# A recurrent layer times a mixture of experts: gates from one guarded divisor, and the state update ahead of match-and-replace

**Trace summary.** One profiled execution on the slowest core, in us unless ns is written; L12 is line 12 of the kernel. 1 busy time (PEld: TensorE's weight loads), 2 busy tenths in 40 slices (PEclk: granted clock), 3 DMA queues, 4 the chain that ended last, 5 costly groups with the idle time before them and its releaser, 6 DMA issues.

```text
span 297.0 us, 9640 instructions; the slowest of 8 cores (292.3 to 297.0 us)
## 1 busy us (share of the span) xinstructions
PE 267.3 (90%) x2800; PEld 255.6 (86%) x2800; DVE 252.6 (85%) x1174; ACT 183.9 (62%) x682; POOL 208.0 (70%) x478
## 2 busy tenths in 40 slices
PE   6389999999999999999999999999999898999920
PEld 6378999999999999989999899989998898999820
DVE  0798566889999989998999989998989998888995
ACT  1325567666767676667777676767666676665420
POOL 3045362486868876798769785997679987877683
PEclk9685799999999999999999999999999999999995
DMA  3899700000000000000000000000000000000000
GB/s 90 245 302 319 264 2 3 1 2 3 1 11 3 11 2 11 2 10 4 1 12 2 10 3 12 1 11 3 10 3 11 2 2 11 12 7 7 8 1 18
DMA packets 4658, 10.67 MB, mean 36 GB/s; under 512 B 1664, under 2 KB 3328, under 8 KB 3712
## 3 DMA queue, kind: packets, MB, share of 16 engines
q1 hardware_dynamic: 4176, 9.44, 10.3%
q10 hardware_dynamic: 432, 0.63, 0.8%
HBM read 9.02 MB, written 1.05 MB: 34 GB/s over the span
## 4 chain that ended last, share of the span: by engine, by line
PE 55%; DVE 31%; issue 6%; POOL 3%; DMA 2%; ACT 1%; DVEq 0%; POOLq 0%
PE e_bank L1227 17%; PE chain_bank L1193 10%; DVE prod L855 5%; PE chain_bank L1207 4%; PE t_bank L1112 3%; DVE total L915 3%; PE factor_bank L1170 3%; DVE acc L921 3%; PE power_bank L1156 3%; PE factor_bank L1164 3%; DMA x_all<-x_rows 2%; PE power_bank L1145 2%; DVE state_vr L844 2%; PE chain_bank L1201 2%; DVE stats L781 2%
## 5 line engine op out<-in xcount | busy, mean ns | idle before, releaser
L1227 PE MATMUL e_bank<-w_hi,xt_lo 128*128 128x256 f16 x256 | 68.6, 274 | 0.0
L408 POOL TENSOR_TENSOR pair<-prod 128x256 f32<-128x256 f32 x62 | 46.8, 755 | 27.1 <-DVE prod L855 27.1
L1227 PE MATMUL e_bank<-w_lo,xt_hi 128*128 128x256 f16 x256 | 65.1, 273 | 0.0
L1227 PE MATMUL e_bank<-w_hi,xt_hi 128*128 128x256 f16 x256 | 64.8, 276 | 0.0
L376 POOL TENSOR_TENSOR xt_lo<-xt,xt_hi 128x256 f16<-128x256 f32 x64 | 42.8, 669 | 26.2 <-ACT xt L574 24.1
L568 ACT ACTIVATE xt_hi<-t_bank 128x256 f16<-128x256 f32 x64 | 24.5, 383 | 46.5 <-PE t_bank L1112 46.5
L1193 PE MATMUL chain_bank<-state_vr,xt 128*128 128x80 f32 x256 | 44.9, 272 | 6.6 <-DVE state_vr L844 5.5
L1193 PEld LDWEIGHTS chain_bank<-state_vr,xt 128*128 128x128 f32 x256 | 38.8, 195 | 11.0 <-DVE state_vr L844 10.6
L855 DVE TENSOR_TENSOR prod<-z_raw,gate 128x512 f32<-128x512 f32 x62 | 43.3, 700 | 0.1
L555 ACT ACTIVATE xs<-x_all,shift,root 128x256 f32<-128x256 f32 x64 | 37.9, 596 | 2.0 <-DVE shift L740 1.5
L562 ACT ACTIVATE z_raw<-e_bank 128x512 f32<-128x512 f32 x64 | 37.6, 588 | 0.6 <-PE e_bank L1227 0.5
(11 more groups left out here) (117 smaller groups left out, 850.0 us busy)
## 6 DMA issues: line engine op xcount, KB each, us to landing
x_all<-x_rows SPq DMA_DIRECT2D x7, 1024.0 KB, 16.6
x_all<-x_rows SPq DMA_DIRECT2D x1, 768.0 KB, 4.5
out_rows<-z_sum SPq DMA_DIRECT2D x12, 64.0 KB, 1.7
w_raw<-experts ACTq DMA_DIRECT2D x1, 512.0 KB, 7.7
x_all<-x_rows SPq DMA_DIRECT2D x1, 256.0 KB, 7.1
out_rows<-z_sum SPq DMA_DIRECT2D x8, 32.0 KB, 1.5
state_raw<-state_t ACTq DMA_DIRECT2D x1, 80.0 KB, 7.1
bias_eta<-bias ACTq DMA_DIRECT2D x1, 24.5 KB, 4.6
```

The lines of the kernel that those rows point to most:

```text
L408: nc.gpsimd.tensor_tensor(pair[:, j % 3].rearrange("p e c -> p (e c)"), prod[:, j % 3, 0:half].rearrange("p e c -> p (e c)"), prod[:, j % ...
L1227: ins = nc.tensor.matmul(bank[:, own, :], x, w[:, own, :], start=(piece == 0), stop=(piece == PIECES - 1), skip_group_check=True)
```

**Timings so far.**

| | before |
|---|---|
| median of 3 runs | 298.9 us (298.15 to 299.37) |
| the profiled execution | 298.83 us |
| its span on the slowest core (all cores) | 297.0 us (292.3 to 297.0) |
| PE busy | 267.3 us (90%) |
| DVE busy | 252.6 us (85%) |
| POOL busy | 208.0 us (70%) |
| ACT busy | 183.9 us (62%) |
| chain that ended last, by engine | PE 55%, DVE 31%, issue 6%, POOL 3%, DMA 2% |

**Computes.**

```python
xn = _layernorm(x)                                   # x: 8 x 1024 x 256
# first factor: a linear state, updated after each of 1024 steps
def step(W, inp):
    xt, vt = inp
    y = xt @ W.T
    err = y - vt
    return W - eta * scale * (err.T @ xt), y
# second factor: 16 experts, the 6 best of each token
logits = xn @ router_w.T + router_b
probs = softmax(logits)
top_p, top_i = top_k(probs, 6)
top_p = top_p / (sum(top_p) + EPS)                   # EPS = 1e-10
gate = zeros(tokens, 16).at[tokens, top_i].add(top_p)
acc = maximum(sum(gate), EPS)
out = sum over e of (xn @ expert_w[e]) * gate[:, e]
out = out / acc + EPS * sum(top_p)
result = x + s * silu(out)
```

**Patch.** The chosen exponentials and all exponentials become the two halves of one tile, and one reduction makes both sums. The gate's factor is now one over `max(chosen sum, EPS * denominator)`, in place of one over the denominator times one over `max(chosen sum / denominator, EPS)`. One over the denominator is still computed, for the term `0.5 * EPS * chosen sum / denominator`, which is now the last routing operation, after the gates. The state update now stands in one place for every iteration, behind the gate factor's reciprocal and ahead of the match-and-replace operations; in iterations without routing it stood ahead of those already, and in routed iterations behind the second reciprocal. Between the choice and the gates a group had nine small VectorE operations (two sums, denominator, its reciprocal, total, guarded total, EPS term, its reciprocal, factor); it now has six, of which the EPS term comes after the gates.

```diff
         top = sb("top", [P, CHUNKS, 8])
         shift_l = sb("shift_l", [P, G_RING, GROUP, EXPERTS])
-        ex = sb("ex", [P, G_RING, GROUP, EXPERTS])
+        sel_ex = sb("sel_ex", [P, G_RING, 2, GROUP, EXPERTS])
         rest = sb("rest", [P, G_RING, GROUP, EXPERTS + 2])
-        sel = sb("sel", [P, G_RING, GROUP, EXPERTS])
+        sel, ex = sel_ex[:, :, 0], sel_ex[:, :, 1]
         sel_u = sb("sel_u", [P, G_RING, GROUP, EXPERTS])
-        ex_sum = sb("ex_sum", [P, G_RING, GROUP])
-        sel_sum = sb("sel_sum", [P, G_RING, GROUP])
+        sums = sb("sums", [P, G_RING, 2, GROUP])
         denom = sb("denom", [P, G_RING, GROUP])
+        bound = sb("bound", [P, G_RING, GROUP])
+        factor = sb("factor", [P, G_RING, GROUP])
         rdenom = sb("rdenom", [P, G_RING, GROUP])
-        total = sb("total", [P, G_RING, GROUP])
-        acc = sb("acc", [P, G_RING, GROUP])
-        racc = sb("racc", [P, G_RING, GROUP])
-        factor = sb("factor", [P, G_RING, GROUP])
         eps_term = sb("eps_term", [P, CHUNKS])
         gate = sb("gate", [P, CHUNKS, EXPERTS])
 
...
-        ROUTE, GUESS, NEWTON = 9, 5, 4 * NEWTON_STEPS
+        ROUTE, GUESS, NEWTON = 6, 5, 4 * NEWTON_STEPS
...
             def exponent(g):
                 act.wait_ge(shifted_l, g + 1)
                 if g >= G_RING:
-                    act.wait_ge(route[g % G_RING], ROUTE * (g // G_RING - 1) + 3)
+                    act.wait_ge(route[g % G_RING], ROUTE * (g // G_RING - 1) + 2)
                 nc.scalar.activation(ex[:, g % G_RING, 0:size(g)], shift_l[:, g % G_RING, 0:size(g)], ACT.Exp).then_inc(ex_ready, 1)
 
             def tanh(g):
...
             def both_sums(g):
+
                 r, n = g % G_RING, size(g)
                 dve.wait_ge(route[g % G_RING], ROUTE * (g // G_RING) + 1)
-                nc.vector.tensor_reduce(sel_sum[:, r, 0:n], sel[:, r, 0:n], AX.X, ALU.add).then_inc(route[g % G_RING], 1)
-                nc.vector.tensor_reduce(ex_sum[:, r, 0:n], ex[:, r, 0:n], AX.X, ALU.add).then_inc(route[g % G_RING], 1)
+                nc.vector.tensor_reduce(sums[:, r, :, 0:n], sel_ex[:, r, :, 0:n], AX.X, ALU.add).then_inc(route[g % G_RING], 1)
 
             def denominator(g):
+
+                r, n = g % G_RING, size(g)
+                dve.wait_ge(route[g % G_RING], ROUTE * (g // G_RING) + 2)
+                nc.vector.scalar_tensor_tensor(out=denom[:, r, 0:n], in0=sums[:, r, 1, 0:n], scalar=EPS,
+                                               in1=sums[:, r, 0, 0:n], op0=ALU.mult, op1=ALU.add).then_inc(route[g % G_RING], 1)
+
+            def guarded_divisor(g):
+
                 r, n = g % G_RING, size(g)
                 dve.wait_ge(route[g % G_RING], ROUTE * (g // G_RING) + 3)
-                nc.vector.scalar_tensor_tensor(out=denom[:, r, 0:n], in0=ex_sum[:, r, 0:n], scalar=EPS,
-                                               in1=sel_sum[:, r, 0:n], op0=ALU.mult, op1=ALU.add).then_inc(route[g % G_RING], 1)
+                nc.vector.scalar_tensor_tensor(out=bound[:, r, 0:n], in0=denom[:, r, 0:n], scalar=EPS,
+                                               in1=sums[:, r, 0, 0:n], op0=ALU.mult, op1=ALU.max).then_inc(route[g % G_RING], 1)
+
+            def gate_factor(g):
+                r, n = g % G_RING, size(g)
+                dve.wait_ge(route[g % G_RING], ROUTE * (g // G_RING) + 4)
+                nc.vector.reciprocal(factor[:, r, 0:n], bound[:, r, 0:n]).then_inc(route[g % G_RING], 1)
 
             def one_over_denominator(g):
                 r, n = g % G_RING, size(g)
-                dve.wait_ge(route[g % G_RING], ROUTE * (g // G_RING) + 4)
                 nc.vector.reciprocal(rdenom[:, r, 0:n], denom[:, r, 0:n]).then_inc(route[g % G_RING], 1)
 
             def weights_total(g):
                 r, n = g % G_RING, size(g)
-                dve.wait_ge(route[g % G_RING], ROUTE * (g // G_RING) + 5)
-                nc.vector.tensor_tensor(total[:, r, 0:n], sel_sum[:, r, 0:n], rdenom[:, r, 0:n],
-                                        ALU.mult).then_inc(route[g % G_RING], 1)
-
-            def guarded_total(g):
-                r, n = g % G_RING, size(g)
                 dve.wait_ge(route[g % G_RING], ROUTE * (g // G_RING) + 6)
-                nc.vector.tensor_scalar(acc[:, r, 0:n], total[:, r, 0:n], EPS, None, ALU.max).then_inc(route[g % G_RING], 1)
-                nc.vector.tensor_scalar(eps_term[:, of(g)], total[:, r, 0:n], 0.5 * EPS, None,
-                                        ALU.mult).then_inc(eps_ready, 1)
-
-            def one_over_total(g):
-                r, n = g % G_RING, size(g)
-                dve.wait_ge(route[g % G_RING], ROUTE * (g // G_RING) + 7)
-                nc.vector.reciprocal(racc[:, r, 0:n], acc[:, r, 0:n]).then_inc(route[g % G_RING], 1)
-
-            def gate_factor(g):
-                r, n = g % G_RING, size(g)
-                dve.wait_ge(route[g % G_RING], ROUTE * (g // G_RING) + 8)
-                nc.vector.tensor_tensor(factor[:, r, 0:n], rdenom[:, r, 0:n], racc[:, r, 0:n],
-                                        ALU.mult).then_inc(route[g % G_RING], 1)
+                nc.vector.scalar_tensor_tensor(out=eps_term[:, of(g)], in0=sums[:, r, 0, 0:n], scalar=0.5 * EPS,
+                                               in1=rdenom[:, r, 0:n], op0=ALU.mult, op1=ALU.mult).then_inc(eps_ready, 1)
 
             def gates(g):
                 r, n = g % G_RING, size(g)
-                dve.wait_ge(route[g % G_RING], ROUTE * (g // G_RING) + 9)
+                dve.wait_ge(route[g % G_RING], ROUTE * (g // G_RING) + 5)
                 dve.wait_ge(sel_scaled, g + 1)
                 nc.vector.tensor_tensor(gate[:, of(g), :], sel_u[:, r, 0:n],
                                         factor[:, r, 0:n].unsqueeze(2).broadcast_to([P, n, EXPERTS]),
...
                 for j in fresh:
                     statistics(j)
                 for g in routed:
-                    one_over_denominator(g)
+                    guarded_divisor(g)
                 for j in fresh:
                     mean_and_variance(j)
                 for g in routed:
-                    weights_total(g)
+                    gate_factor(g)
                 for j in fresh:
                     if j + 1 == NORM_GROUPS[NORM_GROUP_OF[j]][1]:
                         guesses(NORM_GROUP_OF[j])
-                for g in routed:
-                    guarded_total(g)
-                if not routed:
-                    update(k)
+                update(k)
                 for g in group_after(k, MARKED):
                     for j in range(*GROUP_SPANS[g]):
                         replace(j)
                 for g in routed:
-                    one_over_total(g)
-                if routed:
-                    update(k)
-                for g in routed:
-                    gate_factor(g)
+                    one_over_denominator(g)
                 for j in range(CHUNKS):
                     if SUM_ITER[j] == k:
                         sum_experts(j)
                 for g in routed:
                     gates(g)
+                    weights_total(g)
 
 
             choose(G60)
...
             fourth_factor(CHUNKS - 1)
             denominator(G60)
             residual(CHUNKS - 1)
+            guarded_divisor(G60)
+            top_logits(CHUNKS - 1)
+            gate_factor(G60)
+            mark(G62)
             one_over_denominator(G60)
-            weights_total(G60)
-            top_logits(CHUNKS - 1)
-            guarded_total(G60)
-            mark(G62)
-            one_over_total(G60)
             replace(CHUNKS - 2)
             replace(CHUNKS - 1)
-            gate_factor(G60)
+            gates(G60)
             choose(G62)
-            gates(G60)
+            weights_total(G60)
             both_sums(G62)
             gate_experts(CHUNKS - 4)
             denominator(G62)
             sum_experts(CHUNKS - 5)
+            guarded_divisor(G62)
+            silu(G56)
+            gate_factor(G62)
             one_over_denominator(G62)
-            silu(G56)
+            sum_experts(CHUNKS - 4)
+            gates(G62)
             weights_total(G62)
-            guarded_total(G62)
-            sum_experts(CHUNKS - 4)
-            one_over_total(G62)
-            gate_factor(G62)
-            gates(G62)
             gate_experts(CHUNKS - 2)
             silu(G58)
             gate_experts(CHUNKS - 1)
```

**Outcome.** Run time went down by 2.6%.

The changed kernel takes 291.1 us (median of 4 runs, 290.85 to 291.29) against 298.7 us: a ratio of 0.974, with a 95% interval of 0.972 to 0.977. Ratios here compare fast executions alone; a few runs were in a slower state.

The account below looks back on a forecast made before the run. TensorE and VectorE were taken to set the pace in turns, VectorE's routing chain delaying the state update. Some 7 us from groups of four and 2 us from groups of two made about 9 us: 290 us, between 284.5 and 295.5.

Parts of the forecast that it names:

- the term of the routed iteration: In routed iterations, the 0.43 us by which they exceed the 3.75 us of an iteration without routing would go.
- the term that failed: In the iteration behind the routed one, the 0.40 us put down to VectorE's backlog and late start would shrink by half.
- The step that held: Ahead of the routed state update, 1.33 us of `total` and `acc` give way to 0.3 to 0.6 us of `bound`.
- The step that failed: Behind the routed iteration, half of 0.40 us would go, as the one remaining late operation runs after the gates.
- way to the other side: `bound` and late `eps_term` stretch to 0.7 us each, delaying Gram product and second factor: about 301 us; slower: 0.05.
- 0.6 us in each group of four: Routed iteration and the one behind it together: 0.6 of 0.83 us saved per group, some 7 us over 12 groups.
- 0.2 us in each group of two: In the 8 groups of two: hardly less than 0.2 us saved for each, 2 us together.
- a fraction at the end: In the last chunks: another fraction of a microsecond saved.

**Why the prediction was nearly right in its number and half right in its mechanism.**

**The main cause of the 2.6%.** In the kernel before, `total` (a product of two tiles of 4 elements per partition) and `acc` (its guard) each waited on VectorE until the GpSimd operation in flight had ended: 0.71 and 0.60 us in the routed iteration looked at, against 0.16 to 0.17 us for the three calls that met none. The change puts one such operation in their place, the guarded divisor `bound` (0.42 us on the mean in the groups of four), and VectorE's busy time falls by 6.6 us though part of the waiting comes back behind the update. Two runs show it. With these two operations turned into reciprocals of one operand, in the old order and the old number, the kernel took 292.25 us, nearly the changed kernel's 291.1; behind the first 30 to 36 us, which vary, that is 251.6 us against 250.9 changed and 257.9 before. With VectorE's program untouched and two GpSimd operations cut short, `total` fell from 0.51 to 0.17 us in the groups of four, and VectorE's busy time from 252.6 to 238.1 us.

The prediction read the lengths of `total` and `acc` off the profile and said that `bound` and the EPS term might stretch in the same way, but not what stretches them: GpSimd stands nowhere in it.

The Trainium skill, page "SBUF — State Buffer", section "Who interferes with whom", says that a VectorE instruction with two SBUF inputs contends with a GpSimd instruction that reads SBUF, that `tensor_scalar` can enter a mode that uses the shared port pair too, and that the one that issues first has the pair for its whole instruction while the other blocks. The traces agree: 19 of 20 `total` and 16 of 20 `acc` end 0.01 to 0.04 us behind a GpSimd operation, while reciprocals of the same size take 0.15 to 0.18 us. In which mode `acc`, a `tensor_scalar`, ran is not shown.

**290 us, between 284.5 and 295.5.** The time was 291.1 us, a fall of 7.6 us where about 9 was forecast. Of the 7.6 us, 7.0 lie behind the first 30 to 36 us of the kernel; the rest lies in these, which vary by core and run. The number came close because the term of the routed iteration was right and the term that failed was the smaller one.

**The step that held: the update comes 0.7 to 1.0 us earlier, and the routed iteration loses its excess.** In the groups of four the update now starts 3.00 us after the state read on the mean, and started 3.83 us after it before: 0.83 us earlier. TensorE's wait for the state fell from 10.6 to 2.6 us, and the routed iteration from 4.16 to 3.75 us. But the earlier place alone is worth almost nothing: with only the update moved ahead of `total`, that wait fell to the same 2.6 us and the routed iteration to the same 3.75 us, the iteration behind it rose from 4.00 to 4.38 us, and the kernel took 298.05 us, 0.3% less than before. The wait reappeared in front of the product that reads the second factor (4.2 to 13.2 us). What pays is that VectorE has less to get through up to the next second factor.

**The step that failed: the iteration behind the routed one loses half of its 0.40 us, as the one late operation runs after the gates.** It lost nothing: 4.00 us before and after, on the mean of the groups of four; in the group looked at it went from 3.98 to 4.09 us and in five of the groups of two it became longer, from 4.11 to 4.51 us on the mean. Running after the gates does not take an operation off the path: the gates took 0.40 us instead of 0.22, the EPS term 0.28, and TensorE's wait at the reader of the second factor rose from 4.2 to 7.8 us. Without the EPS term and its reciprocal this iteration took 3.82 us. The prediction named the second factor as the next in line, but only for the way to the other side; in its sum it put nothing for it. (Its 0.40 us was also read too large: by TensorE's own starts the iteration exceeded 3.75 us by 0.25.)

**0.6 us in each group of four.** Measured: 4.6 us over the first 11 groups, 0.42 each, all of it in the routed iteration. Over twelve that is some 5 us where 7 were forecast.

**The strongest way to the other side: `bound` and the late EPS term stretch and the wait moves to the second factor.** It happened in part. `bound` took 0.42 us on the mean, inside the forecast 0.3 to 0.6; the EPS term and the gates took the 0.28 and 0.40 us above. Without the EPS term and its reciprocal the changed kernel took 288.45 us, so these cost some 3 us, not enough to turn the sign.

**0.2 us in each group of two, and a fraction at the end.** The stretch with the 12th group of four and six groups of two brought 1.3 us, so some 0.15 us for each group of two if the 12th gave as much as the others. The last chunks, with the last two groups of two, brought 1.1 us. Together that is 2.0 us for the eight groups and the end, where 2 us and a fraction were forecast. In five of the six the routed iteration gained more (4.33 to 3.75 us on the mean) and the one behind it gave part of that back (4.11 to 4.51 us).

**The merged sum and the place ahead of match-and-replace.** One reduction in place of two, put alone into the kernel before, gave 0.5 us behind the first 30 to 36 us, and the operation behind it (the denominator) grew by 0.04 us on the mean. In no iteration of the main loop do routed work and match-and-replace meet, so that part of the change moves nothing there.

**What to carry to other kernels.**

A tiny VectorE operation that is much longer in some calls than in others, with no idle time shown before it, should be put beside GpSimd's timeline: if it ends with GpSimd's operations, its busy time is a wait. It is then worth changing the kind of operation, and not only the number or place of such operations: here reciprocals of one input (0.15 to 0.18 us) and an update with one of its inputs in PSUM (0.25 to 0.29 us in all 63 calls) were not held. Before pricing a wait as a gain, ask which wait is next in line, and put it into the sum: here a reorder removed 8 us of waits at one reader and put 9 us of them at another.

**What the runs showed of the hardware that was not expected.**

A wait of VectorE for GpSimd is shown as busy time of the VectorE operation: `total` has 0.4 us of idle time before all its 12 calls, and 6.1 us of busy time. Freed time can be taken back by the next operation of the same kind: with the sums merged, `denom` grew from 0.297 to 0.342 us; with `total` and `acc` of one operand, the EPS term grew from 0.16 to 0.29 us. The EPS term of the kernel before, issued right behind `acc`, was never held (0.15 to 0.16 us in 20 of 20 calls), though in most a GpSimd operation began within a few hundredths of a microsecond of it (131.66 and 131.68 us). That is no rule: with the two GpSimd operations cut short, 4 of these 20 calls were held for 0.43 us. The waiting goes both ways: GpSimd's `correct` on 8 elements took 0.20 us in 15 of 21 calls of the kernel before, and 0.59 to 0.67 us in the six that began during VectorE's `prod` (a product of two SBUF tiles), each ending 0.06 us behind it.
